# A routed recurrent layer: weight blocks transposed into SBUF, their low part on GpSimd, fewer loops, another order at the start

**Profile.** The page is one execution under the profiler, slowest core; times in us unless marked ns, Lnnn a source line. Parts: engine busy times, 40 slices in busy tenths (PEclk is TensorE's granted clock), DMA queues, the critical chain, the costliest instruction groups (busy, mean ns, idle before and its releaser), DMA issues. The chain is left out here.

```text
span 535.8 us, 11599 instructions
## 1 busy us (share of the span) xinstructions
PE 500.7 (93%) x2776; PEld 393.2 (73%) x2777; DVE 413.7 (77%) x1068; ACT 273.3 (51%) x636; POOL 319.5 (60%) x358
## 2 busy tenths in 40 slices
PE   6669999999999999999897999999998899999993
PEld 6447776777777677777676888888876688887772
DVE  5879999899989998899533777777776577767773
ACT  5546676687667766866521334443433244433341
POOL 3526656766676667667733566666655566656652
PEclk9999999999999999999998999999999899999997
DMA  9895777877787778776437477777775576767620
GB/s 253 345 327 168 248 217 235 261 232 245 240 277 217 244 240 250 228 241 220 144 89 240 162 244 230 231 235 241 231 237 162 182 230 212 227 201 235 217 78 11
DMA packets 65402, 116.90 MB, mean 218 GB/s; under 512 B 8842, under 2 KB 26250, under 8 KB 65300
## 3 DMA queue, kind: packets, MB, share of 16 engines
q1 hardware_dynamic: 47328, 64.59, 37.8%
q0 software_dynamic: 18048, 52.02, 30.2%
HBM read 66.27 MB, written 57.48 MB: 231 GB/s over the span
## 5 line engine op out<-in xcount | busy, mean ns | idle before, releaser
L1036 PE MATMUL ps_s<-w_hi,split 128*128 x284 | 119.4, 420 | 4.8 <-DVE split L864 4.5
L490 POOL DMA_INDIRECT out_dram<-work,tok_out x71 | 73.4, 1033 | 79.1 <-issue 37.4
L1037 PE MATMUL ps_s<-w_lo,split 128*128 x284 | 113.3, 399 | 0.0
L1038 PE MATMUL ps_s<-w_hi,split 128*128 x284 | 113.1, 398 | 0.0
L624 ACT ACTIVATE ps_s<-ps_s 128x512 f32<-128x512 f32 x71 | 41.3, 582 | 140.3 <-PE ps_s L1038 67.1
L955 PE MATMUL ps_s<-bc_hi,split 128*128 128x512 f32 x256 | 104.8, 409 | 0.0
L956 PE MATMUL ps_s<-bc_lo,split 128*128 128x512 f32 x256 | 102.1, 399 | 0.0
L399 POOL TENSOR_TENSOR split<-work,split 128x1024 fp32r<-128x1024 f32 x32 | 76.3, 2384 | 11.3 <-ACT split L548 10.5
L477 POOL DMA_INDIRECT work<-token_rows,tok_in x65 | 67.4, 1037 | 22.9 <-issue 21.6
L417 POOL DMA_INDIRECT slot_table<-token_id,slot_id x64 | 63.3, 988 | 28.6 <-issue 20.1
L864 DVE TENSOR_TENSOR split<-ps_xt,split 128x512 fp32r<-128x512 f32 x71 | 49.0, 690 | 39.3 <-ACT split L619 35.0
(11 more groups left out here) (106 smaller groups left out, 777.8 us busy)
## 6 DMA issues: line engine op xcount, KB each, us to landing
token_rows<-work SPq DMA_DIRECT2D x31, 528.0 KB
work<-in_L_attn_inputs_dram SPq DMA_DIRECT2D x31, 512.0 KB
token_rows<-work SPq DMA_DIRECT2D x29, 512.0 KB
work<-in_L_ffn_expert_w_dram SPq DMA_DIRECT2D x128, 64.0 KB
slot_table<-work SPq DMA_DIRECT2D x1, 4160.0 KB, 15.0
token_rows<-in_L_attn_inputs_dram SPq DMA_DIRECT2D x3, 512.0 KB
out_dram<-work,tok_out POOLq DMA_INDIRECT x71
work<-token_rows,tok_in POOLq DMA_INDIRECT x65
```

The costliest lines, as they stand in the source:

```text
L490: nc.gpsimd.indirect_dma_start(out=out_flat, out_offset=bass.IndirectOffsetOnAxis(ap=tok_out[:, u], axis=0), in_=o_sb[:, u], in_offset=Non ...
L1036: nc.tensor.matmul(z_ps[v], hi, wh, start=(k == 0), stop=False)
L1037: nc.tensor.matmul(z_ps[v], hi, wl, start=False, stop=False)
L1038: last = nc.tensor.matmul(z_ps[v], lo, wh, start=False, stop=(k == CH - 1))
```

**Old kernel.**

| what | value |
|---|---|
| time, median of 3 runs | 535.75 us (532.89 to 541.02) |
| time of the profiled execution | 537.51 us |
| span of its profile | 535.8 us |
| TensorE matmul busy | 500.7 us, 93% |
| VectorE (DVE) busy | 413.7 us, 77% |
| GpSimd (POOL) busy | 319.5 us, 60% |
| ScalarE (ACT) busy | 273.3 us, 51% |

**Computes.**

```python
# recurrence over time, A of 512 factors; then a product with BC (512 x 512)
h_t = h_{t-1} * A + xn_t
s   = hs @ BC
# top-1 routing over 8 experts, gate_w (8 x 512), expert_w (8 x 512 x 512)
chosen = argmax(xn @ gate_w.T)
ffn    = xn + xn @ expert_w[chosen].T
out    = x + s * silu(ffn)
```

**Modification.** In the first stage VectorE's transpose of a weight block goes to an SBUF buffer of its own (two blocks in turn, `w_flat`) and no longer to one PSUM bank. The subtraction that makes `w_lo` moves from VectorE to GpSimd, behind the scatter of the token numbers. ScalarE makes the first group's copy of the gate scores ahead of the root for the third group. The load of the fourth group's `x` is issued ahead of the fill of the slot table, and the wait for the fill on the issuing queue goes. The loops over groups and tiles of GpSimd and ScalarE, and that over tiles of VectorE, are written out; TensorE keeps its loops, and SyncE its own. With the numbers of the tiles known at build time, gathers and scatters take their indices from `slot_tok` directly, without the two small copies per tile on ScalarE (`tok_in`, `tok_out`). Some small tiles are packed into one.

```diff
+        w_flat = sb("w_flat", [P, WR, D], F32)
-        empty_ids = part(at["x"] + (XR - 1) * TPG * D, FILL).bitcast(I32)
+        empty_ids = w_lo[:, BLOCKS - 2:, :].rearrange("p b d -> p (b d)")[:, 0:FILL].bitcast(I32)
...
-        ps_w = bank("ps_w")
-        w_ps = ps_w[:, 0, :]
-        w_turned = w_ps.rearrange("p (k q) -> p k q", k=CH)
-        w_blocks = w_ps.rearrange("p (k i r) -> p i k r", k=CH, r=Q)
+        w_turned = [w_flat[:, v].rearrange("p (k q) -> p k q", k=CH) for v in range(WR)]
+        w_blocks = [w_flat[:, v].rearrange("p (k i r) -> p i k r", k=CH, r=Q) for v in range(WR)]
...
 # SyncE
             for c in range(WR):
                 load_w(0, c)
+            load_x(0, XR - 1)
             sp.wait_ge(empty_ready, 1)
             nc.sync.dma_start(table_fill, ...).then_inc(table_empty, 16)
-            sp.wait_ge(table_empty, 16)
-            load_x(0, XR - 1)
             for c in range(XR - 1):
                 copy_x(0, c)
...
 # GpSimd
+            def block_low(it, c):
+                pool.wait_ge(w_hi_done, 4 * it + c + 1)
+                nc.gpsimd.tensor_tensor(block_of(w_lo, it, c), w_turned[c % WR], block_of(w_hi, it, c),
+                                        ALU.subtract).then_inc(w_lo_done, 1)
...
                 scatter_ids(it, c)
+                if left >= LATE:
+                    block_low(it, c)
                 if left >= 2:
                     add_identity(it, c + 2)
-            with pool.Fori(1, GROUPS // 4 - 1) as it:
-                for c in range(4):
-                    group(it, c)
+            for c in range(GROUPS):
                 group(0, c, left=GROUPS - 1 - c)
...
+            for c in range(GROUPS - LATE, GROUPS):      # behind the read of the slot table
+                block_low(0, c)
             def gather(it, c):
-                if isinstance(it, int) and n < RR:
-                    pool.wait_ge(slot_tok_ready, 1)
-                    tok = slot_tok[:, n:n + 1]
-                else:
-                    pool.wait_ge(tok_in_ready, n - RR + 1)
-                    pool.wait_ge(o_ready, n - RR + 1)
-                    tok = tok_in[:, u]
+                pool.wait_ge(slot_tok_ready, 1)
+                wait(pool, o_ready, n - RR + 1)
...
             def scatter(it, c):
-                pool.wait_ge(tok_out_ready, n + 1)
                 pool.wait_ge(o_ready, n + 1)
...
 # ScalarE, group
                 if start:
+                    copy_parts(0, 1)
                     root(0, 2)
                 if left >= 2:
                     normalise(it, c + 2, 0)
-                if left >= 1:
+                if left >= 1 and not start:
                     copy_parts(it, c + 1)
...
 # ScalarE, tile
+            for c in range(TILES):
                 silu(0, c)
-                ids_out(0, c)
+                if c + 2 < TILES:
+                    high_x2(0, c + 2)
...
 # VectorE
             def turn_w(c):
                 dve.wait_ge(w_ready, c + 1)
-                wait(dve, w_lo_done, c)
-                nc.vector.transpose(w_blocks, ...)
+                wait(dve, w_lo_done, c - WR + 1)
+                nc.vector.transpose(w_blocks[c % WR], ...)
-            def block_low(it, c):
-                nc.vector.tensor_tensor(block_of(w_lo, U // CH * it, c), w_turned, block_of(w_hi, U // CH * it, c),
-                                        ALU.subtract).then_inc(w_lo_done, 1)
...
-                if left >= LATE:
-                    block_low(it, c)
```

More of the change, by code:

```diff
@@ L93, in bass_recurrent_routed @@
         xnt = sb("xnt", [P, CH, GT], F32)
+        xnt_flat = xnt.rearrange("p c n -> p (c n)")
+        e_row = xnt_flat[0:1, 0:TILES].bitcast(I32)
+        pick = xnt_flat[:, PLANNED:PLANNED + 4]
+        blk_row = xnt_flat[:, PLANNED + 4:PLANNED + 5].bitcast(I32)
+        w_flat = sb("w_flat", [P, WR, D], F32)
         SIZES = {"x": XR * TPG * D, "hs": 2 * CH * GT, "s": 2 * TPG * (O + PAD), "w": WR * D}
@@ L141, in bass_recurrent_routed @@
         ones_f = sb("ones_f", [P, E], F32)
-        warm = sb("warm", [P, 1], F32)
-        e_row = sb("e_row", [1, TILES], I32)
+        small = sb("small", [P, 24], F32)
+        warm, eps_col, j_col = (small[:, v:v + 1] for v in range(3))
+        std2, half, std, top, first = (small[:, 4 + 2 * v:6 + 2 * v] for v in range(5))
+        shift = small[:, 16:20].rearrange("p (v t) -> p v t", v=2)
         score_sb = sb("score_sb", [P, GT], F32)
@@ L151, in bass_recurrent_routed @@
         mv = sb("mv", [P, 4, TPG, 2], F32)
[L152 to L157, removed]
         ranked = sb("ranked", [P, TPG, E], F32)
-        first = sb("first", [P, TPG], F32)
         onehot = sb("onehot", [P, 2, TPG, E], BF16)
@@ L163, in bass_recurrent_routed @@
         seen = sb("seen", [P, 2, TPG, E], BF16)
[L164 to L168, removed]
         def bank(name, n=1):
@@ L257, in bass_recurrent_routed @@
         slot_tok_ready = sem("slot_tok_ready")
-        tok_in_ready = sem("tok_in_ready")
-        tok_out_ready = sem("tok_out_ready")
         xn2_ready = sem("xn2_ready")
@@ L440, in group @@
                 scatter_ids(it, c)
+                if left >= LATE:
+                    block_low(it, c)
                 if left >= 2:
                     add_identity(it, c + 2)
-            for c in range(4):
-                group(0, c)
-            with pool.Fori(1, GROUPS // 4 - 1) as it:
-                for c in range(4):
-                    group(it, c)
-            for c in range(GROUPS - 4, GROUPS):
+            for c in range(GROUPS):
                 group(0, c, left=GROUPS - 1 - c)
@@ L464, in gather @@
                 n = RR * it + c
-                if not isinstance(it, int):
-                    pool.to_reg(n - RR + 1)
                 pool.wait_ge(x_copied, 16 * (XR - 1))
@@ L469, in gather @@
                     pool.wait_ge(x_stored[v], 16 * (GROUPS // XR - (1 if v < XR - 1 else 0)))
-                if isinstance(it, int) and n < RR:
-                    pool.wait_ge(slot_tok_ready, 1)
-                    tok = slot_tok[:, n:n + 1]
-                else:
-                    pool.wait_ge(tok_in_ready, n - RR + 1)
-                    pool.wait_ge(o_ready, n - RR + 1)
-                    tok = tok_in[:, u]
+                pool.wait_ge(slot_tok_ready, 1)
+                wait(pool, o_ready, n - RR + 1)
                 nc.gpsimd.indirect_dma_start(
                     out=row_sb[:, u], out_offset=None, in_=rows,
-                    in_offset=bass.IndirectOffsetOnAxis(ap=tok, axis=0),
+                    in_offset=bass.IndirectOffsetOnAxis(ap=slot_tok[:, n:n + 1], axis=0),
                     bounds_check=TOKENS - 1, oob_is_err=False).then_inc(row_loaded[u], 16)
@@ L484, in scatter @@
                 n = RR * it + c
-                if not isinstance(it, int):
-                    pool.to_reg(n + 1)
                 pool.wait_ge(slot_tok_ready, 1)
-                pool.wait_ge(tok_out_ready, n + 1)
                 pool.wait_ge(o_ready, n + 1)
                 nc.gpsimd.indirect_dma_start(
-                    out=out_flat, out_offset=bass.IndirectOffsetOnAxis(ap=tok_out[:, u], axis=0),
+                    out=out_flat, out_offset=bass.IndirectOffsetOnAxis(ap=slot_tok[:, n:n + 1], axis=0),
                     in_=o_sb[:, u], in_offset=None,
@@ L551, in block_high @@
                 act.wait_ge(wt_done, 4 * it + c + 1)
-                nc.scalar.copy(block_of(w_hi, it, c), w_turned).then_inc(w_hi_done, 1)
+                nc.scalar.copy(block_of(w_hi, it, c), w_turned[c % WR]).then_inc(w_hi_done, 1)
             def take_s(it, c):
@@ L600, in group @@
                     root(it, c + 3)
[L602 to L608, removed]
+            for c in range(GROUPS):
+                group(0, c, left=GROUPS - 1 - c, start=(c == 0))
             take_s(0, GROUPS - 1)
@@ L768, in turn_w @@
                 dve.wait_ge(w_ready, c + 1)
-                wait(dve, w_lo_done, c)
-                nc.vector.transpose(w_blocks, w_stage[:, c % WR].rearrange("p (i k r) -> p i k r", i=CH, r=Q)
+                wait(dve, w_lo_done, c - WR + 1)
+                nc.vector.transpose(w_blocks[c % WR], w_stage[:, c % WR].rearrange("p (i k r) -> p i k r", i=CH, r=Q)
                                     ).then_inc(wt_done, 1)
-            def block_low(it, c):
-                n = U * it + c
-                dve.wait_ge(w_hi_done, n + 1)
-                nc.vector.tensor_tensor(block_of(w_lo, U // CH * it, c), w_turned, block_of(w_hi, U // CH * it, c),
-                                        ALU.subtract).then_inc(w_lo_done, 1)
             for c in range(2):
@@ L850, in _ @@
             nc.vector.tensor_copy(slot_tok[:, :], slot_ps[:, 0:TILES]).then_inc(slot_tok_ready, 1)
-            block_low(0, GROUPS - 1)
             def normalise(it, c):
```

**Outcome.** New time over old: 0.9936, so faster.

The changed kernel took 530.99 us (median of 17 runs, 528.21 to 532.57); the kernel before took 534.40 us beside it (17 runs, 531.36 to 542.55). The ratio is 0.9936, 95% interval 0.9918 to 0.9953: 3.4 us faster. The upper end of the spread moved more than the lower: 542.55 to 532.57 against 531.36 to 528.21. In a second comparison the ratio was 0.9952 (0.9924 to 0.9981). The ratios leave out executions of over 1.5% above the fastest one of their kernel, the medians hold all of them, so the two can differ a little.

What follows compares the result with a forecast made beforehand. TensorE was taken to bound both stages once they run. Gains of 3.5 + 1.5 + 0.5 = 5.5 us, off 535.75, gave about 530 us, 8 times in 10 between 523 and 537.

Steps and rivals of the forecast that it cites:

- the start: 20 to 40 us: early score copy and early load of x recover half of TensorE's idle time, 3.5 us.
- the second stage: Stretch of 400 to 450 us: direct indices and written-out loops let gathers go out sooner, worth 1.5 us.
- the planning step: Planning step: counted as a gain of 0.5 us, with no reason given.
- the moved subtraction: Steady groups: about 1.2 us on GpSimd, fitting its 1.7 us wait for expert weights; nothing lost, nearly nothing won.
- The rival that I named: GpSimd's subtraction is late or slows VectorE through common memory: 0.4 us more per group, 543 us; no own chance given.
- VectorE's relief: 32 groups: VectorE loses about 21 us of subtraction, but TensorE has only some 0.3 us idle in 50 to give back.

**Why the prediction was right in its time and wrong in its parts.**

The forecast was 530 us, 5.5 us less than before, from 3.5 us at the start, 1.5 us in the second stage and 0.5 us in the planning step. The measured time is 530.99 us, 3.4 us less (ratio 0.9936, 0.9918 to 0.9953). Time and direction hold, the terms do not: the start and the planning step gave nothing that lasted, the second stage about twice its 1.5 us, and that for another reason than mine. That the forecast lies within 1 us of the measured time is luck, two errors against each other and a kernel before that was timed at 534.40 us now and not at 535.75.

**The main cause is the second stage.** With its part alone put into the kernel before (tile loops written out, indices taken directly, no index copies) the kernel took 530.36 us, beside 530.48 for the whole change and 533.35 for before. The kernel before lets TensorE idle 4.7 of the 200 us from 300 to 500 us in the profiled execution, nearly all of it in two stalls of 2.27 us, and behind the second the granted clock is 0.50 for 3.41 us (1.2 of 2.4 GHz). With the part alone it idles 0.25 us, at a clock of 1.00. The profiled pair differs by 8.1 us from first to last silu, the medians by 3.4 us in total: the loss differs from one execution to the next, and the narrower spread of the changed kernel fits that. I gave this term 1.5 us; with 3.0 us measured it was undersized by half. The reason that I gave for it, gathers that go out sooner, is not borne out. From the end of a tile's last addition to its scatter, which the next gather follows, the median is 0.92 us before and 0.89 after. From 300 to 520 us VectorE waits 16.3 us for gathered rows before and 22.0 us in the changed kernel, whose TensorE loses nothing by it.

**The start was the step that failed.** I counted 3.5 us from three waits of TensorE for the score copy and from late loads of `x`. The 7.5 us of the three are a sum over 8 to 62 us; two of them, 6.2 us, lie in the stretch of 20 to 40 us to which I put them all, and half of the 8.0 us that TensorE idles there would be 4.0 us. The waits did shrink, to 2.6 us, and the eighth group came 2.8 us earlier. But a lead at the start counts only if everything behind keeps it. It was 2.0 us at the end of the first stage and gone at the first silu, which came 1.2 us later than before. The kernel with the second-stage part alone has no early start. It took 530.36 us; one with the start besides, the subtraction on VectorE and the block in SBUF, took 530.25 us in the same comparison, so the start was worth 0.1 us there, within the noise. I had taken a gain at the start for a gain at the end. One result leaves a doubt: in another comparison, whose kernel before took 539.13 us, the changed kernel with its start undone took 533.64 us (ratio 0.9935, 0.9902 to 0.9967) and the one with the subtraction on VectorE and the start kept 529.69 us in 6 runs (0.9856, 0.9807 to 0.9904). The two intervals overlap by 0.0002, so a part of the gain may be the start's in some comparisons.

**Where the lead went.** In the trace, 1.3 us of it went behind the moved subtraction. I called it nearly free in the steady groups, by its 1.2 us in a wait of 1.7 us. It takes 1.31 us and fits, but GpSimd works in order. The subtraction of the last group but one stands ahead of the last group's count and scatter, and the last scatter of token numbers starts 9.59 us behind the last cast, not 8.26; with the subtraction back on VectorE it is 8.31. In the steady groups the period between the casts of the 10th and the 31st group is 7.73 to 7.82 us in the five traces with the subtraction on GpSimd, and 7.65 to 7.76 in the six with it on VectorE; over 21 groups the middle values differ by about 1.5 us. In time the two places of the subtraction could not be told apart (530.25 us on VectorE, 530.48 on GpSimd). The rival that I named, 0.4 us more per group, did not come. The planning step, from which I counted 0.5 us, gave none: from the last scatter of token numbers to the first gather the kernel before takes 10.4 us and the changed one 10.7. "GPSIMD Engine Reference", section "Performance versus the Vector engine", of the Trainium skill has GpSimd at 1.96 times VectorE's time for an addition of two tensors at 2048 elements; here the subtraction takes 1312 against 662 ns, 1.98 times, at 512.

**The rest went to the first tiles.** From the second tile's transposes to the first silu the changed kernel takes 6.2 us and the kernel before 5.0 (287.42 to 293.60, 287.39 to 292.40). The mean granted clock from 260 to 296 us is 0.81 against 0.91. The engine had idled 2.1 us ahead of the first tile, against 1.6. This differs between traces: with the subtraction on VectorE one trace has 0.95 and 5.1 us from those transposes to the silu, another 0.86 and 6.8 us, and the changed kernel's second trace has 0.86 and 4.7 us. So this last 1.2 us cannot be put down to the change by these traces.

**VectorE's relief was worth nothing**, as forecast: 21 us of work taken off it, and TensorE's busy time in 150 to 200 us stays (49.70 and 49.62). VectorE only waits longer for ScalarE's root, 22.4 instead of 11.1 us from 60 to 250. "Perfetto Trace Analysis", section "Identifying the Most-Contended Engine", of the Trainium skill says that TensorE's matmul busy time is a bad measure of headroom and that weight-load busy time is a better one. The trace agrees in part: with the second-stage part alone the matmuls on record from 300 to 500 us rose by 3.5% (953 to 986), the weight-load busy time by 2.8% (158.66 to 163.09 us) and the matmul busy time by 2.3%, so weight load came a little nearer to the work done.

**What stays open** is which part of the second stage does it, and by which way. In these profiled executions, one of each kernel, "idle" is TensorE's idle time from 300 to 500 us, and a late step is one of over 3.4 us between two silus. GpSimd's tile loop is written out in all but the first:

| kernel | index copies | loops of ScalarE, VectorE | idle | late steps |
|---|---|---|---|---|
| before | yes | yes | 4.70 us | 15 |
| before, all tile loops written out | yes | no | 0.00 us | 0 |
| changed, copies put back | yes | no | 7.92 us | 14 |
| before, copies dropped | no | yes | 0.29 us | 6 |
| changed, loops put back | no | yes | 0.49 us | 13 |
| changed, start undone | no | no | 0.00 us | 5 |
| changed | no | no | 0.03 us | 1 |

TensorE lost more than 0.5 us only in executions with the index copies. So the copies are not cleared: a copy on ScalarE waits for the landing of the scatter three tiles back, and in the execution with the copies put back the stalls come about every third tile. But another kernel with the copies lost nothing in its one trace. In time, writing out the loops and keeping the copies gave 0.9893 (0.9854 to 0.9932), dropping the copies and keeping the loops of ScalarE and VectorE 0.9931 (0.9889 to 0.9974), and the intervals overlap. Neither is shown to be the cause. Late silus are no measure of the loss either: 13 of them went with 0.49 us of idle time.

**What to carry to other kernels.**

A lead gained early is to be followed by marks (the same instruction of the same group in both traces) to the end; a stretch with more busy time proves nothing yet. An instruction that fits an engine's idle time still delays what stands behind it, and that costs where the steady flow ends: the last group deserves its own look. Where single profiled executions differ by more than medians do, look at the spread, and read the trace of a long run too: what it shows may be the very loss that is sought.

**What the runs showed of the hardware.**

- The kernel before itself had medians of 533.35 to 539.13 us in four comparisons; the changed one 530.48 and 530.99 in two. One and the same kernel (the subtraction back on VectorE) had a ratio of 0.9856 in one comparison and 0.9942 in the next.
- With GpSimd 82% busy from 150 to 200 us VectorE's scan took 724 ns, beside 723 before, and the transpose 696 ns, beside 696 into PSUM before (means over 60 to 220 us). With the subtraction back on VectorE and the block still in SBUF the transpose took 682 ns, in two traces. So it got 14 ns, 2%, longer beside the subtraction on GpSimd. "SBUF — State Buffer", section "SBUF: two separate sides", of the Trainium skill tells of a port pair that VectorE and GpSimd share as an exclusive lock, which on VectorE's side an operation in a two-port mode or with two inputs from SBUF takes. The scan here has one of its two streams from PSUM and the transpose has a single input; no run tries whether the 14 ns have to do with that lock.
- VectorE waits for gathered rows in every trace of the second stage, with or without loops, from 300 to 500 us 12.5 to 26.0 us in 15 to 32 waits, the longest of each trace 1.7 to 2.4 us. In the same stretch TensorE is idle for 4.7 us in the kernel before, for 7.9 us in the changed kernel with the index copies put back, and for 0.5 us or less in the others.
- The granted clock is 0.50 (1.2 of 2.4 GHz) for 3.41 us from 423.85 us in the kernel before, after TensorE had idled twice for 2.27 us; from 300 to 500 us it is 0.99 there and 1.00 in all other traces. With the copies put back, seven stalls of 0.8 to 1.5 us from 416 to 482 us left it at 1.00.
